# Two-layer graph kernel: one-engine work items, sets of four batches, normalisation on ScalarE, rounds written out

## The diff under test

- Items are split so that each is one engine's elementwise work (g, q, o for gates; f, i, c for forget product, input product and new cell; w, h, l for the new state, its high and its low part; r for the low part of the graph layers' result), and each stream has its own sequence. Order, START and END are new merges.
- The state of the LSTM lies in two sets of four batches, in H as in h_hi and h_lo (before, H was batch by batch and the parts lay in runs of eight). The first step reads h_hi and h_lo themselves, in place of first_hi and first_lo.
- GpSimd keeps only rstd. The forget product and the two low parts go to DVE. The norms' centring, scaling and maximum become one ScalarE Relu per batch with scale and bias; DVE makes the bias from mean and rstd.
- sigmoid(z) is computed as (tanh(z/2)+1)/2: ScalarE uses Tanh for all gates, the 0.5 and the 1.0 go into DVE's scalar_tensor_tensor and into the weights.
- The bound of the softmax is the row maximum of the scores after leaky, taken on DVE, and goes in as the bias of one Exp per batch.
- The store is issued by SyncE. The matmuls' low-part products come after both gates' high-part products of an item. The 4-row bias matmul takes 128 rows, all but four of them zero.
- The loop of six rounds is written out on all engines.

```diff
-LOW_BY_GPSIMD = (0, 6)
+SEQS = {
+    "A": """U.0 m.0 H.0 m.1 m.2 U.1 m.3 H.1 M.0 m.4 M.1 R.0 r.0 m.5 R.1 g.0 r.1 o.0 i.0 t.0 g.1 w.0 i.1 h.0 o.1 t.1
...
+        w.3 h.3 W.0 W.1 l.3 g.4 n.2 W.2 i.4 o.4 t.4 x.5 w.4 h.4 l.4 g.5 f.5 q.5 o.5 n.3 i.5 c.5 S.0 add.0 S.1
...
         def windows(buf, step):
...
             nw = P // p
-            v = buf[:, 0:nw * p * GB].rearrange("q (w p b) -> q w p b", p=p, b=GB)
-            return v[:, :, k, :]
+            v = buf[:, :].rearrange("q (a t c) -> q a t c", c=RUN, t=P)[:, :, 0:nw * p, :]
+            return v.rearrange("q a (w p) c -> q a w p c", p=p)[:, :, :, k, :]
...
+        def act_norm(act, N, g, piece):
+            if piece in (7, 8):
+                if piece == 7:
+                    act.wait_ge(N.shift_ready, g + 1)
+                for b in range((piece - 7) * BB, (piece - 6) * BB):
+                    c = slice(b * P, (b + 1) * P)
+                    last = nc.scalar.activation(N.y[:, c], N.x[:, c], ACT.Relu, bias=N.shift[:, b:b + 1],
+                                                scale=N.rstd[:, b:b + 1])
+                last.then_inc(N.done, 1)
...
                     nc.scalar.activation(S.gate[scratch(k)][:, gate, 0:w], S.ps[block.bank][:, 0:w],
-                                         ACT.Tanh if gate == G else ACT.Sigmoid,
-                                         bias=bias[:, c:c + 1]).then_inc(S.emptied["act"][part], 1)
+                                         ACT.Tanh, bias=bias[:, c:c + 1],
+                                         scale=1.0 if gate == G else 0.5).then_inc(S.emptied["act"][part], 1)
...
             elif kind == "exp":
-                act.wait_ge(S.scores_ready, q * 2 + k + 1)
-                nc.scalar.activation(half(S.prob, k), half(S.prob, k), ACT.Exp).then_inc(S.exp_ready, 1)
+                act.wait_ge(S.top_ready, q * 2 + k + 1)
+                for b in range(k * BB, (k + 1) * BB):
+                    c = slice(b * P, (b + 1) * P)
+                    last = nc.scalar.activation(S.prob[:, c], S.prob[:, c], ACT.Exp, bias=S.top[:, b:b + 1])
+                last.then_inc(S.exp_ready, 1)
...
-            elif piece == 7:
-                dve.wait_ge(N.centred, 2 * (g + 1))
+            elif piece == 6:
                 dve.wait_ge(N.rstd_ready, g + 1)
-                nc.vector.scalar_tensor_tensor(by_batch(N.y[:, :]), by_batch(N.y[:, :]), 0.0,
-                                               N.rstd[:, :].unsqueeze(2).to_broadcast([P, GB, P]),
-                                               ALU.max, ALU.mult).then_inc(N.done, 1)
+                nc.vector.scalar_tensor_tensor(N.shift[:, :], N.mv[:, :, 0], -1.0, N.rstd[:, :], ALU.mult, ALU.mult)\
+                    .then_inc(N.shift_ready, 1)
...
+            elif kind == "f":
+                w = width_of(k)
+                forget = S.gate[scratch(k)][:, F, 0:w]
+                wait_emptied(dve, S, q, S.blocks[f"g.{k}"][gates_of(k).index(F)])
+                nc.vector.scalar_tensor_tensor(forget, forget, 1.0, S.cell[scratch(k)][:, 0:w], ALU.add, ALU.mult)\
+                    .then_inc(S.forget_ready, 1)
...
+                if kind == "w":
+                    wait_emptied(dve, S, q, S.blocks[f"g.{k}"][gates_of(k).index(O)])
+                    dve.wait_ge(S.tanh_ready, r * NSTEP + k + 1)
+                    for o_a, t_a, whole_a in by_set(k, o, t, whole) if final else [(o, t, whole)]:
+                        last = nc.vector.scalar_tensor_tensor(whole_a, o_a, 1.0, t_a, ALU.add, ALU.mult)
+                    last.then_inc(S.h_whole, 1)
+                elif kind == "h":
+                    dve.wait_ge(S.h_whole, r * NSTEP + k + 1)
+                    nc.vector.tensor_copy(hi, whole).then_inc(S.h_hi_ready, 1)
+                else:
+                    dve.wait_ge(S.h_hi_ready, r * (NSTEP - 1) + k + 1)
+                    nc.vector.tensor_tensor(lo, whole, hi.bitcast(fp32), ALU.subtract).then_inc(S.h_split, 1)
...
-            elif kind == "g" and STEPS[k][1] > 0:
-                w = width_of(k)
-                forget = S.gate[scratch(k)][:, F, 0:w]
-                wait_emptied(pool, S, q, blocks(item)[gates_of(k).index(F)])
-                nc.gpsimd.tensor_tensor(forget, forget, S.cell[scratch(k)][:, 0:w], ALU.mult)\
-                    .then_inc(S.forget_ready, 1)
...
-            with eng.Fori(1, ROUNDS - 1) as r:
+            for r in range(1, ROUNDS - 1):
                 steps(ORDER, r)
```

More of the change, by code:

```diff
@@ L25 @@
 GATES = 4
+RUN = 4
 I, F, G, O = range(GATES)
@@ L77, in part_of @@
         return NEXT
-    return ATT if kind in ("m", "V", "W", "S", "add", "leaky", "exp", "PT", "out", "store") else LSTM
+    return ATT if kind in ("m", "V", "W", "S", "add", "leaky", "top", "exp", "PT", "out", "store") else LSTM
 class Block:
@@ L93, in gates_in, with plan_blocks @@
     n = len(gates_of(step))
[L94 to L100, removed]
+    return {"x": range(n), "g": range(2), "q": range(2, n - 1), "o": range(n - 1, n)}[kind]
+EMPTIER = {"U": "act", "H": "act", "M": "dve", "R": "dve", "T": "dve", "V": "act", "W": "act", "S": "dve",
+           "PT": "act", "out": "dve"}
+def plan_blocks(seq):
     plan, held = [], None
-    for item in SEQ:
+    for item in seq:
         kind, number = split(item)
-        if kind in emptier:
-            name, members, engine = item, [number], emptier[kind]
+        if kind in EMPTIER:
+            name, members, emptied_in = item, [number], {"R": "r", "S": "add"}.get(kind, kind)
+            made = [(number, f"{emptied_in}.{number}")]
         elif kind == "x":
-            name, members, engine = f"g.{number}", range(len(gates_of(number))), "act"
-        elif kind in "gq" and STEPS[number][1] == 0:
-            name, members, engine = f"g.{number}", gates_in(item), "act"
+            name, made = f"g.{number}", [(m, f"{k}.{number}") for k in "gqo" for m in gates_in(f"{k}.{number}")]
+        elif kind in ("g", "q", "o") and STEPS[number][1] == 0:
+            name, made = f"g.{number}", [(m, item) for m in gates_in(item)]
         else:
-            held = None if kind == "q" else held
+            held = None if kind == "o" else held
             continue
@@ L114, in plan_blocks @@
         held = item if kind == "x" else None
[L115 to L118, removed]
+        for j, emptied_in in made:
+            part, engine = part_of(item), EMPTIER.get(kind, "act")
+            plan.append(Block(name, j, part, engine, sum(b.part == part for b in plan), (seq.index(emptied_in), j),
                               len(plan) % NBANK))
-    return plan
-PLAN = plan_blocks()
-def blocks(item):
-    return [b for b in PLAN if b.item == item]
+    for b in plan:
+        b.rank = 1 + sum(o.part == b.part and o.engine == b.engine and o.emptied < b.emptied for o in plan)
+    return plan
+PLANS = {name: plan_blocks(seq) for name, seq in SEQS.items()}
 def total(part, engine=None):
[L131 to L139, removed]
+    return sum(b.part == part and engine in (None, b.engine) for b in PLANS["A"])
+AHEAD = 62
+TURNS = ("AABBBBABBABABABBBBBABBBABBABABBBABBABBBBAABAABBABABABAABAABABABBBABABBBABABBAAABBAABBBABABBAAABABAAB"
+         "BBBBABABABABBABABAABABABAAABBAABAABAABBABBABABBAAABBBAAAAAAAAAABAABAAAABAAABAAABAAABBBAABBABBBBAAABA"
+         "BABABABAAAAABBBBBBBBAAABBAABAABBAAABAABBBABBABAABABBAABAAAABBABAAABAABBBBABBAABABBAAAAABBABBBABAAB")
 def merge(turns, A, B):
@@ new lines @@
+FIRST_NORM = [(f"n.{k}", -1) for k in range(9)]
+START_STEPS = {"A": FIRST_NORM + taken({LSTM, NEXT}, SEQS["A"], 0),
+               "B": FIRST_NORM + taken({LSTM, NEXT}, SEQS["B"], 0)
+               + taken({LSTM, ATT, NEXT}, SEQS["B"][:AHEAD], 1)}
+START_TURNS = ("BBBBBBAAABBBBBAAABBABBBBABBBBBBBBBBBBBAABBBBBBBBBBABBBBBBABBBBBAABBBBAABABBBBBBBBBBBBBBAABABBBBABBAB"
+               "BBABBAABABBABAABBBBABABABAAAABABBABBABBABBABBBBAABABBABABBAAAABBBBBAAAABBABAABABBBAAABABABBABAAAABAA"
+               "AAAABBAABAABBABBBBAABBABBBAAAABBBAAAABAABBBBAABAABBBBBBAABAABABABBBBAAABBABAABBBBABAABABBAAAABAAABBA"
+               "AABBBBAAABABBBAABABB")
@@ L220, in build @@
             c = "ab"[s]
+            S.plan = PLANS["AB"[s]]
+            S.blocks = {item: [b for b in S.plan if b.item == item] for item in {b.item for b in S.plan}}
             S.x_res = sb("x_res_" + c, [P, COLS])
@@ L303, in build @@
         fills = sem("fills")
-        FILLS = 6
+        FILLS = 8
         diag_ready = sem("diag_ready")
@@ L307, in build, with weight_scale @@
         prep_step = sem("prep_step")
-        PREP_STEPS = 14
+        PREP_STEPS = 15
         weights_hi = sem("weights_hi")
         weights_split = sem("weights_split")
+        def weight_scale(which, p):
+            return 1.0 if (which, p) == (0, 1) else 0.5
         def by_batch(ap, b=GB):
@@ L318, in windows @@
             if part is not None:
-                v = buf[:, :].rearrange("q (t b) -> q t b", b=GB)[:, :, part * BB:(part + 1) * BB]
-                return v.rearrange("q t b -> q b t")
```

(136 more changed lines are left out.)

209 lines of the change are left out of this document (82 added, 127 removed).

## The computation

```python
h = max(layernorm(x), 0)
h = relu(adj @ (h @ Wg0 + bg0));  h = relu(adj @ (h @ Wg1 + bg1))     # per batch
for p in 1..4:                       # windows of p neighbouring nodes
    wins = h[:, :nw*p].reshape(B*nw, p, 128)                          # nw = 128 // p
    last = lstm_last(Wih[p-1], Whh[p-1], bias[p-1], wins)             # gates i, f, g, o
    h[:, last node of every window] = last
x = x + h
h = max(layernorm(x), 0);  Wh = h @ W;  s1 = Wh @ a1;  s2 = Wh @ a2
e = leaky_relu(s1[:, None] + s2[None, :], 0.2), masked where adj == 0
return x + softmax(e) @ Wh
```

## Baseline

| | |
|---|---|
| time, median of 3 | 972.86 us (968.13 to 973.75) |
| profiled execution, its own time | 973.77 us |
| its span | 972.0 us |
| PE busy | 822.5 us (85%) |
| DVE busy | 784.2 us (81%) |
| ACT busy | 563.1 us (58%) |
| POOL busy | 302.8 us (31%) |
| mean granted PE clock | 0.937 of full speed |

### Profiler output for the unedited kernel

How to read it: one execution, slowest core, us unless ns; L and a number is a source line. 1 busy time by engine, 2 the same in 40 slices (tenths; PEclk the granted TensorE clock), 3 DMA queues, 4 the chain that set the end, 5 groups by cost and what they waited for, 6 DMA issues and landing times.

```text
span 972.0 us, 15568 instructions
## 1 busy us (share of the span) xinstructions
PE 822.5 (85%) x4948; PEld 711.6 (73%) x4948; DVE 784.2 (81%) x1769; ACT 563.1 (58%) x1084; POOL 302.8 (31%) x262
## 2 busy tenths in 40 slices
PE   5797979797998979889798997979799797989765
PEld 3676868686887768678677877867688776868655
DVE  5768687879887897878879888888988788787784
ACT  2665564656656475565656556465665647567542
POOL 1213151524324142431424234152422404241220
PEclk8899999899998989989899998989999898999997
DMA  8000101020020201002020010202002020100001
GB/s 203 1 1 1 44 1 45 1 64 2 1 66 0 65 0 42 24 0 65 0 66 0 19 46 0 66 0 65 0 0 66 0 65 0 43 2 1 22 22 43
DMA packets 52428, 28.03 MB, mean 29 GB/s; under 512 B 1428, under 2 KB 51480, under 8 KB 52376
## 3 DMA queue, kind: packets, MB, share of 16 engines
q1 hardware_dynamic: 35736, 19.09, 7.3%
q10 hardware_dynamic: 16640, 8.39, 2.9%
HBM read 19.09 MB, written 8.39 MB: 28 GB/s over the span
## 4 chain that ended last, share of the span: by engine, by line
PE 58%; DVE 30%; ACT 5%; issue 5%; SPq 0%; DMA 0%; POOL 0%; DVEq 0%
PE ps_a L383 4%; PE ps_b L383 4%; PE ps_a L438 4%; PE ps_a L431 4%; PE ps_a L432 3%; PE ps_b L438 3%; DVE cell_a L620 3%; PE ps_b L431 3%; PE ps_b L432 3%; DVE cell_b L620 3%; PE ps_b L450 3%; PE ps_a L450 3%; PE ps_b L454 3%; PE ps_b L451 2%; DVE H_a L636 2%
## 5 line engine op out<-in xcount | busy, mean ns | idle before, releaser
L515 ACT ACTIVATE gates_a<-ps_a,bias 128x256 f32<-128x256 f32 (+2 forms) x312 | 161.0, 564 | 111.9 <-PE ps_a L454 86.2
L515 ACT ACTIVATE gates_b<-ps_b,bias 128x256 f32<-128x256 f32 (+2 forms) x312 | 158.4, 563 | 79.1 <-PE ps_b L454 64.8
L707 POOL TENSOR_TENSOR gates_b<-gates_b,cell_b 128x256 f32<-128x256 f32 (+2 forms) x48 | 42.7, 890 | 237.9 <-ACT gates_b L515 237.9
L707 POOL TENSOR_TENSOR gates_a<-gates_a,cell_a 128x256 f32<-128x256 f32 (+2 forms) x48 | 43.5, 906 | 231.1 <-ACT gates_a L515 231.0
L450 PE MATMUL ps_b<-t_hi_b,W_h_hi 128*128 128x256 f32 (+2 forms) x192 | 67.4, 351 | 46.3 <-DVE t_hi_b L641 46.3
L450 PE MATMUL ps_a<-t_hi_a,W_h_hi 128*128 128x256 f32 (+2 forms) x192 | 67.8, 353 | 44.8 <-DVE t_hi_a L641 44.8
L431 PE MATMUL ps_a<-h_hi_a,W_x_hi 128*128 128x256 f32 (+2 forms) x264 | 93.2, 353 | 6.6 <-DVE h_hi_a L641 3.6
L431 PE MATMUL ps_b<-h_hi_b,W_x_hi 128*128 128x256 f32 (+2 forms) x264 | 92.5, 351 | 6.7 <-DVE h_hi_b L641 6.6
L438 PE MATMUL ps_a<-h_lo_a,W_x_hi 128*128 128x256 f32 (+2 forms) x264 | 89.3, 338 | 7.9 <-DVE h_lo_a L556 4.5
L438 PE MATMUL ps_b<-h_lo_b,W_x_hi 128*128 128x256 f32 (+2 forms) x264 | 89.2, 338 | 4.2 <-DVE h_lo_b L556 3.9
L432 PE MATMUL ps_a<-h_hi_a,W_x_lo 128*128 128x256 f32 (+2 forms) x264 | 88.1, 334 | 0.0
(11 more groups left out here) (190 smaller groups left out, 2359.6 us busy)
## 6 DMA issues: line engine op xcount, KB each, us to landing
x_norm_b<-in_x SPq DMA_DIRECT2D x8, 512.0 KB, 5.6
x_norm_a<-in_x SPq DMA_DIRECT2D x8, 512.0 KB, 5.1
x_res_b<-in_x SPq DMA_DIRECT2D x8, 512.0 KB, 4.0
x_res_a<-in_x SPq DMA_DIRECT2D x8, 512.0 KB, 3.9
out_x<-xo_b ACTq DMA_DIRECT2D x8, 512.0 KB, 3.2
out_x<-xo_a ACTq DMA_DIRECT2D x8, 512.0 KB, 3.2
hn_a<-in_WihT SPq DMA_DIRECT2D x2, 256.0 KB, 4.1
hT_a<-in_WhhT SPq DMA_DIRECT2D x1, 256.0 KB, 5.1
```

The lines of the kernel that those rows point to most:

```text
L515: nc.scalar.activation(S.gate[scratch(k)][:, gate, 0:w], S.ps[block.bank][:, 0:w], ACT.Tanh if gate == G else ACT.Sigmoid, bias=bias[:, c: ...
L707: nc.gpsimd.tensor_tensor(forget, forget, S.cell[scratch(k)][:, 0:w], ALU.mult)\
```

## Measured

Faster: a run takes 17.9% less time than it did.

The changed kernel takes 796.75 us (median of 4 runs, 795.81 to 799.27) beside 970.91 us for the kernel before on the same chip: ratio 0.821, 95% interval 0.8176 to 0.8245. That is 174 us faster; the profiled span is 794.5 us long, that of before 972.0.

What follows compares the result with a forecast made beforehand. TensorE, 822.5 of 972.0 us busy, was taken to set the pace, with its some 150 us of idle time in reach. 972.9 - 59 (waits) - 10 (clock) - 12 (restarts, exp waits) gave about 892 us, range 862 to 935.

Steps and rivals of the forecast that it cites:

- the first mechanism: DVE, working beside GpSimd's long stretch of subtractions and centring, is slowed just where PE needs the state's high part.
- the sum 972.9 - 59 - 10 - 12: Time before, less 59 us of PE's waits, 10 of clock, 12 of loop restarts and end exp waits: about 892 us.
- The 5 us waits in each round come from GpSimd's stretch; shrinking them gives 59 us, the clock 10 more: PE's wait for the state's high part from DVE shrinks about 3.7 us in 16 rounds; PE's clock, 0.937, recovers.
- ACT loses 38 us of table loads and gains about 95, and at 58% it has room: ScalarE gains 256 short norm pieces and 96 of exp, estimated at 0.27 us each, and has room for them.
- DVE, forecast to end under 720 us busy: DVE gains 43 us of forget products and the low parts, loses 39 of norm scaling and over 100 of slowing.
- the one wait that was large: PE's wait for the high part of the state from DVE: 91 us of some 150 us idle.
- PE's clock gives back perhaps 10 us: PE's clock, 0.937 on average, dips after the 5 us waits; shrinking these gives back perhaps 10 us.
- PE's own work stays: TensorE's own work, 822.5 us busy before, stays, so it should be over 90% busy.
- The loop's restarts and the exp waits at the end: 10 to 15 us: Restarts of the loop and waits for exp at the end give another 10 to 15 us; 12 in the sum.
- The way to the other side: Forget products and ScalarE pieces queue before gates' items, about 1 us per recurrent step: about 1,010 us; slower: 0.07.

## Afterwards

### Why the prediction was wrong

The prediction was 892 us, with 862 to 935 as its range; measured were 796.8 us. The direction, the place and the first mechanism were right. The step that failed is one that was left out of the sum 972.9 - 59 - 10 - 12: it has no term for the new order of work, which is worth 132.6 us, and it takes TensorE's own work as fixed but for 10 us, where its busy time fell by 67. In terms of the span, the sum took 71 us from TensorE's idle time and 10 from its busy time; measured were 110 and 67.

**What the change did, in short.** Two causes of about equal size, each shown by a run. GpSimd no longer holds DVE up: with GpSimd given the same operations again, as many and as wide, on tiles that nobody reads, the changed kernel takes 915.6 us and not 796.8, 118.8 us more. And the new order keeps TensorE fed: with all new operations but the old order it takes 929.4 us, 132.6 us more. With both taken back it takes 1036.0 us, 62 us above the 973.5 of the kernel before. So the new operations by themselves cost time, which had no term either and hides part of the two gains: 62 us lost, 106.6 gained by freeing GpSimd in the old order, 132.6 by the new order. These runs all have the loop written out; with it back, the changed kernel loses 52.2 us of its gain. What the new order is worth with the loop in place, or with the old operations, wasn't measured.

**"The 5 us waits in each round come from GpSimd's stretch; shrinking them gives 59 us, the clock 10 more": right in the cause and for the waits, too low for the clock.** In the kernel before, with GpSimd's centring and subtraction cut from 128 to 2 columns per batch and the exp's scale set to 0, order and loop kept, the time falls by 79.1 us, to 894.7, and TensorE's wait for the high part of the state from 91 to 29 us. The 69 us of the sum were 79: TensorE's idle time fell by 62 us and its busy time, as its clock rose from 0.937 to 0.970, by 20. That the 59 came so near is partly luck: 12 of the waits before were about 5 us long (4.85 to 5.21), one 4.3 and two about 3, and they shrank by about 3.1 us and not by 3.7; most of the rest of the 91 us was a second, shorter wait of about 1.4 us, which went too.

**"ACT loses 38 us of table loads and gains about 95, and at 58% it has room": right in the amount, in part by luck, and wrong in the use of it.** ACT's busy time went from 563.1 to 619.5 us, where the sum gives 620. But the pieces are longer than the 0.27 us reckoned: the 256 norm pieces alone take 104.5 us, 0.41 each, and norms and exp together 127 us more than before, taken by themselves; the engine's busy time, which counts overlapping instructions once, rose by less. And room on average was not room where the order put the work: with the new operations in the old order, TensorE waits 24 us for ScalarE's gates, ScalarE holds 21% of the chain, the norms at its head. That run also has the loop written out and GpSimd almost idle, and is still 35 us slower than the old operations with GpSimd's stretch cut (929.4 beside 894.7). Which of the moved work makes up these 35 us wasn't taken apart. DVE, forecast to end under 720 us busy, ended at 645.0.

**The order: not in the sum, 132.6 us.** The prediction goes by the one wait that was large. That wait was the largest, not the only one: with the new operations in the old order and GpSimd out of the way, TensorE is still idle some 11% of its middle stretch (107.3 us busy in 120), with the new order 0.6% (119.3 in 120). Of the order's gain some 90 us are idle time and 46 busy time. Which of its traits does it, one sequence for each stream, the finer items or the particular merge, wasn't tried; that the low-part products come behind the high-part ones isn't it, as the run in the old order has that too.

**"PE's clock gives back perhaps 10 us", "PE's own work stays": mis-sized, 67 us.** The number of matmuls stayed at 4948, but their busy time fell from 822.5 to 755.1 us. Most of that is the clock. Over the whole span the lower clock took 0.063 of 972.0 us before, 61 us, and 0.008 of 794.5 after, 6 us, so at most 55 of the 67 can be the clock; in the trace, over TensorE's busy stretches alone, it is some 46. What makes up the rest wasn't taken apart. In the kernel before TensorE stood about 5 us in 12 of the 16 rounds of the streams, and behind such a wait its matmuls ran at half speed for some 3 us. The trace shows it (windows of PE before: busy us, then clock):

```profile
520.00:525.00 5.00, 5.00 (x32) 1.00 0.00 0
525.00:530.00 5.00, 0.15 (x2) 0.95 0.00 0
530.00:533.00 3.00, 3.00 (x13) 0.51 0.00 0
533.00:536.00 3.00, 3.00 (x18) 1.00 0.00 0
```

A clock of 0.51 of 2.4 GHz is its lower level of 1.2 GHz, and TensorE had stood still before it fell. In the changed kernel, where it stands 3.3 us in the middle 600, the clock there is 1.00. So its busy time before was no lower bound of the time after. The predicted 892 us looked safe beside a busy time of 822.5; the kernel came out below that busy time.

**"The loop's restarts and the exp waits at the end: 10 to 15 us": about right for the exp waits, wrong in kind for the loop.** TensorE's waits for the last exps went from 10.2 to 1.0 us. Writing the loop out gains nothing in the kernel before (977.5 beside 973.8 us) and 52.2 us in the changed one (796.8 beside 848.9 with the loop). A restart leaves DVE without instructions for 4 us in the old kernel, with TensorE busy all the while on queued work; in the new one it is twice 5 us, and TensorE, which has work for 1.3 us more, then stands 9.4 us.

**The way to the other side** (forget products and short ScalarE pieces in front of the gates, 1,010 us) has no run of its own. The new operations in the old order with GpSimd busy are indeed slower than the kernel before, 1036.0 us, but there TensorE waits 130 us for the high part of the state, with DVE held up by GpSimd; that the time lies near 1,010 doesn't show the mechanism.

### What to carry to other kernels

A change that moves work between engines and a change of the order must be priced together: the same operations took 1036.0, 929.4, 915.6 or 796.8 us by order and by what GpSimd did beside them. Before summing up one large wait, ask what the bottleneck engine would do with that wait gone, and don't take its busy time for a floor where its granted clock is below full. A hidden cost, such as the loop's restart here, was worth nothing while the engine that counts had a queue in front of it (0 us gained), and cost 52.2 us once that engine hardly ever idled.

### What was not expected of the hardware

GpSimd's operations, 36% of the span in all and the added ones with nobody waiting for them, added 131 us to DVE's busy time (645.0 to 776.1 us). A loop restart cost DVE twice about 5 us and TensorE 9.4 us, then some 3 us at half clock. On ScalarE, four norm pieces of 128 columns took 1.63 to 1.74 us in a row in the changed kernel, where one operation of 512 columns in SBUF took 0.62 us.
